# Graph layer with layernorm: x loaded in seven transfers (80 + 6 x 8 partitions) instead of one of 128

### Which function is being tuned?

```python
# x: (8192, 64), adj: (8192, 8192), W: (64, 64), b: (64,), all float32
h = x @ W
out = adj @ h + b
y = x + out
return (y - mean(y)) / sqrt(var(y) + 1e-5)      # over the 64 features of a row
```

### What does the change do?

SyncE loads x in seven transfers: partitions 0 to 79 in one, then 80 to 127 in six of 8 partitions each. All raise the same semaphore, and TensorE waits for 7 x 16 = 112 on it instead of 16. Each partition still receives its 16 KB of x as one contiguous stretch, at the same place.

```diff
+
+    WIDE = 80
+    NARROW = 8
...
         @block.sync
         def _(sp):
-            sp.dma_start(x_sb, x.rearrange("(p m) k -> p m k", m=XP)).then_inc(x_landed, 16)
+            x_rows = x.rearrange("(p m) k -> p m k", m=XP)
+            sp.dma_start(x_sb[0:WIDE], x_rows[0:WIDE]).then_inc(x_landed, 16)
+            for p in range(WIDE, P, NARROW):
+                sp.dma_start(x_sb[p:p + NARROW], x_rows[p:p + NARROW]).then_inc(x_landed, 16)
...
         @block.tensor
         def _(pe):
             pe.wait_ge(consts_ready, 1)
-            pe.wait_ge(x_landed, 16)
+            pe.wait_ge(x_landed, (1 + (P - WIDE) // NARROW) * 16)
```

More of the change, by code:

```diff
@@ L56, in gnn_residual_layernorm @@
     assert len(BANKS) == PAIRS and VPT * 2 * 8 == SQ
-    assert XP == 2 * SQ and CHUNKS == XP and 2 * QUAD >= XP * F
+    assert (P - WIDE) % NARROW == 0 and XP == 2 * SQ and CHUNKS == XP and 2 * QUAD >= XP * F
     assert all(sum(widths) == QUAD for widths in LOTS.values())
```

### Where does the old version spend its time?

The page is one execution under the profiler, slowest core; times in us unless marked ns, Lnnn a source line. Parts: engine busy times, 40 slices in busy tenths (PEclk is TensorE's granted clock), DMA queues, the critical chain, the costliest instruction groups (busy, mean ns, idle before and its releaser), DMA issues.

```text
span 665.2 us, 11691 instructions
## 1 busy us (share of the span) xinstructions
PE 556.1 (84%) x5184; PEld 421.3 (63%) x5184; DVE 606.2 (91%) x429; ACT 75.9 (11%) x205; POOL 275.3 (41%) x336
## 2 busy tenths in 40 slices
PE   4698688898788798788898878898888899799896
PEld 4587566566555476555575556565655566589896
DVE  2899999998999999999999999999999999999997
ACT  3400000001010100101001010100101001011120
POOL 7604443325443334542335442434533435437610
PEclk9989888998889989889988979988889979899898
DMA  8999999999999999999999999999999999999991
GB/s 350 424 422 420 420 421 420 421 420 422 422 420 423 422 423 421 424 422 422 421 422 423 421 423 423 423 421 423 422 422 422 421 424 422 423 419 420 418 407 67
DMA packets 41164, 273.07 MB, mean 411 GB/s; under 512 B 5296, under 2 KB 7216, under 8 KB 9264
## 3 DMA queue, kind: packets, MB, share of 16 engines
q0 software_dynamic: 38016, 268.45, 97.0%
q1 hardware_dynamic: 2880, 4.20, 1.8%
q10 hardware_dynamic: 240, 0.03, 0.0%
HBM read 270.57 MB, written 2.10 MB: 410 GB/s over the span
## 4 chain that ended last, share of the span: by engine, by line
DMA 41%; PE 38%; POOL 9%; DVE 8%; issue 4%; ACT 0%; POOLq 0%; DVEq 0%; ACTq 0%
DMA ring<-in_adj_dram,quarter 41%; PE acc L326 33%; POOL ring L509 9%; DVE ring L467 7%; PE acc L331 3%; PE rows_ps L346 1%; PE acc L339 1%; POOL quarter L503 0%; DVE slope L454 0%; ACT sum_t L279 0%; DVE stats L416 0%; DVE late_moments L436 0%; DVE late_stats L434 0%; DVE root L458 0%; PE late_ps L352 0%
## 5 line engine op out<-in xcount | busy, mean ns | idle before, releaser
L467 DVE STREAM_TRANSPOSE ring<-ring 128x2048 f32<-128x2048 f32 (+1 forms) x264 | 587.9, 2238 | 52.7 <-DMA ring<-in_adj_dram,quarter 49.9
L326 PE MATMUL acc<-ring,h 128*64 128x256 f32 x3584 | 451.6, 403 | 89.6 <-DVE ring L467 89.6
L326 PEld LDWEIGHTS acc<-ring,h 128*64 128x64 f32 x3584 | 310.4, 145 | 203.6 <-DVE ring L467 96.9
L509 POOL DMA_INDIRECT ring<-in_adj_dram,quarter x248 | 234.5, 945 | 347.8 <-PE acc L326 280.6
L331 PE MATMUL acc<-ring,h 128*64 128x128 f32 x1024 | 62.4, 278 | 3.8 <-DVE ring L467 2.7
L331 PEld LDWEIGHTS acc<-ring,h 128*64 128x64 f32 x1024 | 59.1, 140 | 5.1 <-issue 2.9
L263 ACT ACTIVATE sum_t<-acc,bias_col 128x256 f32<-128x256 f32 x22 | 10.4, 474 | 243.6 <-PE acc L326 243.6
L233 ACT COPY rows_sb<-rows_ps 128x128 f32<-128x128 f32 x30 | 8.0, 266 | 215.9 <-PE rows_ps L346 215.9
L339 PEld LDWEIGHTS acc<-x_t,ident 128*64 128x64 f32 x256 | 26.7, 178 | 7.1 <-issue 6.9
L339 PE MATMUL acc<-x_t,ident 128*64 (+1 forms) x256 | 27.3, 265 | 0.0
L346 PEld LDWEIGHTS rows_ps<-fold,half_sum 128*128 128x128 f32 x120 | 15.6, 190 | 10.7 <-issue 10.7
(11 more groups left out here) (43 smaller groups left out, 47.7 us busy)
## 6 DMA issues: line engine op xcount, KB each, us to landing
ring<-in_adj_dram,quarter POOLq DMA_INDIRECT x248, 17.6
ring<-in_x_dram SPq DMA_DIRECT2D x1, 2048.0 KB, 8.3
out_dram<-normed SPq DMA_DIRECT2D x15, 128.0 KB, 7.0
ring<-in_adj_dram,piece POOLq DMA_INDIRECT x16, 26.2
out_dram<-late_normed SPq DMA_DIRECT2D x4, 32.0 KB, 2.0
w<-in_L_gnn_W_dram ACTq DMA_DIRECT2D x2, 16.0 KB, 6.4
bias_col<-in_L_gnn_b_dram ACTq DMA_DIRECT2D x1, 0.2 KB
```

The lines of the kernel that those rows point to most:

```text
L326: return nc.tensor.matmul(bank(2 * i)[e * F:(e + 1) * F, 0:2 * P], h[:, chunk, :], rows, start=(chunk < 2), stop=(chunk >= CHUNKS - 2))
L467: return nc.vector.transpose(at, at)
L509: pool.indirect_dma_start(ring[:, s, n % RING, :], None, adj_quarters, bass.IndirectOffsetOnAxis(ap=quarter[:, j:j + 1], axis=0),).then_in ...
```

### What were the times without the change?

| | us |
|---|---|
| median of 3 runs | 667.33 (666.96 to 668.46) |
| the profiled execution's own time | 666.95 |
| its span in the profile | 665.2 |
| PE busy | 556.1 (84%) |
| DVE busy | 606.2 (91%) |
| POOL busy | 275.3 (41%) |
| ACT busy | 75.9 (11%) |
| DMA | 273.07 MB, mean 411 GB/s |
| adj, software queue | 268.45 MB, 97.0% of 16 engines |
| chain of waits that ended last | DMA 41%, PE 38%, POOL 9%, DVE 8% |

### What was predicted before the run?

The prediction took the adj stream through sixteen full DMA engines (422 GB/s) as the bound, with the start's cost covered. Counting 1.4 of a 1.8 us shift at the end gave 667.3 - 1.4 = 665.9 us, range 664.9 to 669.1.

### Faster or slower?

Slower: a run takes 2.2% more time than it did.

The changed kernel took 682.4 us (679.78 to 683.04, six runs) against 667.14 us (666.8 to 668.46, six runs) for the kernel before. The ratio is 1.0221, with a 95% interval of 1.0211 to 1.0232: 15.3 us slower. The forecast was 665.9 us.

A forecast was written before the change was run, and what follows sets the result against it.

The forecast's parts named there:

- The stream of adj sets the pace and the engines are full from 40 to 600 us: Middle of the kernel: sixteen DMA engines full (share 1.01, 422 GB/s), VectorE starting each transpose when its part lands.
- The change moves no byte less, and the engines carry 176 and 80 KB instead of 128 each: Load of x: 8-partition pieces reach one fixed half of the engines; 48 KB at 26.4 GB/s shifts each half 1.8 us.
- The half that is late at the end may be the one relieved, and the ends cross: End of the adj stream: late half gains 1.8 us, early half loses as much; 1.4 us counted as gain; faster 0.46.
- The start is covered: a later x fits into PE's idle 5 us: Before PE's first product at 32.2 us: six more issues at 0.38 us and x 2 or 3 us later cost nothing.
- the queue is deep enough: POOL's issue of adj's fourth tile may slip harmlessly, since parts land a median 17.6 us after issue.
- The strongest way to slower was 669.1 us, by the same 1.8 us: End of the adj stream: the half given more x is already late, so 667.3 + 1.8 us; slower had 0.25.
- Both cases: End of the adj stream: late half relieved, 665.9 us (faster 0.46), or late half loaded more, 669.1 us (slower 0.25).

### Why was the prediction wrong?

The main cause of the 15.3 us is the place that the pieces of x are written to. One transfer of 128 partitions covers all of SBUF's partitions; a piece lets its engines write into a part of them only, at the narrowest 8 neighbouring ones. The packets of x took 1.15 us (the piece of 80) and 1.64 us at the median (the pieces of 8), instead of 0.61 us, and those of adj that moved meanwhile 0.97 instead of 0.31 us. From 2 to 40 us the DMA engines of the changed kernel delivered 251 GB/s against 408 before, worth 14.1 us at the stream's 422 GB/s. With the rows read by the six narrow pieces spread and the partitions written left alone the kernel took 683.02 us; with only the partitions written spread over 80 to 127 it took 676.38 us. So 6.6 us hang on which of these partitions a piece writes. That the rest is a matter of place too rests on two more kernels: x in eight transfers that each cover all 128 partitions took 668.55 us, 1.7 us over the kernel before, and x in two transfers of 64 partitions 671.76 us, 4.9 us over.

Step by step:

- *The stream of adj sets the pace and the engines are full from 40 to 600 us.* Right: 422 GB/s and a share of 1.01 in both kernels. Since nothing there has slack, what the start lost stayed lost to the end.
- *The change moves no byte less, and the engines carry 176 and 80 KB instead of 128 each, so the effect is 48 KB at 26.4 GB/s, 1.8 us one way or the other.* This is the step that failed. That a piece of 8 partitions uses 8 engines agrees with the packets counted, 48 more on SyncE's queue. The Trainium skill, "DMA: Bandwidth & Descriptors", section on why a DMA increments its semaphore by 16, lets a transfer use the largest number of engines up to 16 that divides its partitions, which is 8 for such a piece; the 48 packets agree. But the sum took 26.4 GB/s for each engine wherever it writes. That rate is the one of transfers over all 128 partitions. A packet of 16 KB in 1.15 us is 14 GB/s, one in 2.34 us is 7 GB/s.
- *The half that is late at the end may be the one relieved, and the ends cross.* No gain of that kind shows. In the changed kernel the DMA share takes 6 us to fall from 0.90 to 0.12 near the end; before, it took 4 us from 0.97 to 0.12. Which engines are late the share can't show, as it is a mean of all sixteen. What this costs was not run by itself. The three kernels with six pieces of 8 (this one, and those with the rows read or the partitions written spread) lost 1.2 to 1.6 us more than the data missing from 2 to 40 us explains; the four others (x as 80 and 48 partitions, as 80 and three times 16, as twice 64, and as eight transfers of 128), in which all sixteen engines share each piece, between -0.3 and 0.8 us more. By these sums it is at most a side effect.
- *The start is covered: a later x fits into PE's idle 5 us.* This missed too. It looked only at when x is there and whether PE has slack. x came 18 us later, not 2 or 3. Nine of these us alone cost little: with x in eight transfers over all partitions it landed at 18.3 us instead of 9.2 us, the first product with adj began 4.6 us late, and the kernel took 668.55 us, 1.7 us more than before. What costs is that adj's own packets were held up: VectorE got its first part at 27.1 us instead of 11.0 us. No run delays x by 18 us and leaves adj alone. In the changed kernel the DMA engines had work all the while (share 1.00 from 2 to 40 us, and 420 GB/s from 28 us on), though the fourth tile's first part was issued at 38.2 us instead of 19.6 us; that the queue is deep enough for this was right.
- *The strongest way to slower was 669.1 us, by the same 1.8 us.* The measured loss is eight times that. Both cases stood on the same sum of bytes for each engine, and neither had a term for a slower write.

The rivals of the cause. A fixed cost for each transfer is out as the main cause: eight transfers over all partitions cost 1.7 us. The idle half of the engines is out as the main cause: with three pieces of 16 partitions, which all sixteen engines share, the kernel took 674.42 us, 7.5 us over before. Narrowness in the count of partitions is not needed either: two even transfers of 64 partitions took 671.76 us, 4.9 us over before, with packets of 1.26 us.

The Trainium skill, "SBUF — State Buffer", section "Door 1: The DMA port swizzle", names sixteen ports for DMA, each serving two groups of four neighbouring partitions, with 0 to 63 on eight of them and 64 to 127 on the other eight. It has 0 to 63 at 196 GB/s for 1 MiB. This case's traces agree in the main: two transfers of 64 partitions ran at 229 to 262 GB/s in the windows from 3 to 5 us, and from the first to the last packet of x 2.1 MB took 10.3 us, 203 GB/s; in the window from 4 to 5 us one transfer of 128 reached 426 GB/s. No trace names the port of a write. By its 27.2 GB/s for a port, 128 KB into 8 neighbouring partitions, which is two ports, need 2.4 us (an estimate from that page); the bursts came every 3.5 us, with adj's packets in between.

That writes to a crowded place hold up another queue's packets is shown by the packets of adj: 0.97 us while x was loading, 0.31 us later, and 0.60 us with the same pieces written to partitions spread over 80 to 127. The Trainium skill, "DMA: Bandwidth & Descriptors", section "Back-pressure in remote DMA", says of transfers between cores that stalled writes stall the engine's other queues too. The slower packets of adj fit that within one core, but whether they wait in the engine or at the partitions that they write was not told apart.

What stays open: writing the six pieces of 8 spread over partitions 80 to 127 left 9.5 us of loss, where one piece of 48 on the same partitions, in place of the six, left 5.9 us. The eight engines' larger load and partitions that still collide may both be in the 3.6 us between them; they were not separated. The rows read were varied for the pieces of 8 only, not for the pieces of 80, 64 or 48.

### What carries over to other kernels?

Before you split a load, ask which partitions its engines write at the same moment: a transfer over all 128 partitions ran at 426 GB/s, halves of 64 at 229 to 262 GB/s, and pieces of 8 held all DMA together at 93 to 204 GB/s. If a load must be cut, cut its columns: eight transfers of 128 partitions cost 1.7 us, one of 80 partitions and six of 8 cost 15.3 us. The load itself still lands later when it is cut by columns (18.3 us instead of 9.2 us here), which matters where something waits for it. Look at the GB/s and not at the DMA share, which stayed at 1.00 from 2 to 40 us while packets took two to three times as long.

### What did the runs show of the hardware that was not expected?

- A piece of 16 partitions, written by sixteen engines, cost no more than one of 8 partitions and half the bytes, written by eight. In the changed kernel the windows from 3 to 8 us lack 0.8 MB against the kernel before, or 1.9 us; this is taken as the wide transfer's part. The rest of the 14.1 us of missing data is 2.0 us for each of the six pieces of 8. With three pieces of 16 the missing data are 7.8 us, and (7.8 - 1.9) / 3 = 2.0 us for each. With the six pieces of 8 written to partitions spread over 80 to 127 they are 7.9 us, 1.0 us for each.
- Transfers of another queue suffer too: the 8 KB packets of adj, whose own transfers cover all 128 partitions, took three times as long (0.97 against 0.31 us) for as long as x was being written.
- With x in eight transfers over all partitions, so in packets of 2 KB beside adj's of 8 KB, x landed at 18.3 us instead of 9.2 us although the packets of both took about what they usually take (0.08 us for 2 KB, 0.31 us for 8 KB). In the 15.6 us from its first to its last packet x moved 2.1 MB and adj 3.5 MB; in the kernel before adj moved 0.4 MB beside x. Whether the small packets or the number of transfers shifts the shares so was not tested.
